# Three reorderings in a transformer block kernel: an early subtraction, a routing exponential, and one slot's output

**Trace summary.** One profiled execution on the slowest core, in us unless ns is written; L12 is line 12 of the kernel. 1 busy time (PEld: TensorE's weight loads), 2 busy tenths in 40 slices (PEclk: granted clock), 3 DMA queues, 4 the chain that ended last, 5 costly groups with the idle time before them and its releaser, 6 DMA issues.

```text
span 316.2 us, 5074 instructions; the slowest of 8 cores (313.3 to 316.2 us)
## 1 busy us (share of the span) xinstructions
PE 297.9 (94%) x1638; PEld 232.8 (74%) x1638; DVE 238.8 (76%) x594; ACT 195.1 (62%) x404; POOL 145.0 (46%) x140
## 2 busy tenths in 40 slices
PE   8879998999999989889899999998999999999995
PEld 5557785887887866466677777766776669999994
DVE  4679899879788897987778878803548538898674
ACT  2545654363775433589558866799879875565451
POOL 2455655461111125522446865888556741361032
PEclk9999999999999999999799999999999999999999
DMA  4993513630206201103000300000000040001600
GB/s 151 277 309 87 180 38 67 182 98 1 69 0 147 54 0 37 30 4 66 1 2 0 69 0 1 2 2 0 2 1 2 21 113 4 0 2 27 127 0 19
DMA packets 11098, 17.35 MB, mean 55 GB/s; under 512 B 2048, under 2 KB 6592, under 8 KB 10816
## 3 DMA queue, kind: packets, MB, share of 16 engines
q1 hardware_dynamic: 10080, 16.58, 19.7%
q10 hardware_dynamic: 992, 0.44, 0.5%
HBM read 14.56 MB, written 0.33 MB: 47 GB/s over the span
## 4 chain that ended last, share of the span: by engine, by line
PE 60%; DVE 18%; ACT 10%; issue 4%; DMA 3%; POOL 3%; SPq 1%; POOLq 0%; ACTq 0%; DVEq 0%
PE ps L969 5%; PE ps L974 5%; PE ps L970 5%; PE ps L1157 4%; DVE h_lo_f L844 4%; PE ps L1044 4%; PE ps L1188 4%; PE ps L1192 4%; PE ps L1189 4%; PE ps L1130 4%; PE ps L1158 4%; PE ps L1132 4%; PE ps L1131 4%; DVE ps L796 3%; DMA w_last_f<-in_w_last 3%
## 5 line engine op out<-in xcount | busy, mean ns | idle before, releaser
L505 POOL TENSOR_TENSOR probs_lo<-probs,probs_hi 128x512 fp32r<-128x512 f32 (+1 forms) x69 | 80.3, 1174 | 52.8 <-ACT probs_hi L590 26.7
L578 ACT ACTIVATE h_hi_f<-ps 128x512 fp32r<-128x512 f32 (+1 forms) x128 | 61.9, 490 | 63.8 <-PE ps L974 63.4
L844 DVE SCALAR_TENSOR_TENSOR h_lo_f<-ps,h_hi_f 128x512 fp32r<-128x512 f32 (+1 forms) x128 | 69.5, 551 | 16.2 <-ACT h_hi_f L578 15.8
L589 ACT ACTIVATE probs<-ps 128x512 f32<-128x512 f32 x80 | 44.8, 560 | 27.3 <-PE ps L1162 12.6
L590 ACT ACTIVATE probs_hi<-ps 128x512 fp32r<-128x512 f32 x80 | 44.7, 559 | 0.0
L796 DVE CUSTOM_DVE_ANT_0 ps<-ps,mask_q 128x512 f32<-128x512 f32 (+1 forms) x64 | 39.5, 652 | 3.8 <-PE ps L1044 3.6
L1044 PE MATMUL ps<-k_twice,q_both 128*128 128x512 f32 (+1 forms) x96 | 30.8, 395 | 1.6 <-DVE neg_max L796 0.9
L1157 PE MATMUL ps<-q_both,k_twice 128*128 128x512 f32 x80 | 30.6, 383 | 1.4 <-ACT probs_hi L590 1.3
L1188 PE MATMUL ps<-probs_hi,v_hi 128*66 128x512 f32 x80 | 31.3, 391 | 0.0
L928 POOL TENSOR_TENSOR acc_f<-acc_f,shared 128x512 f32<-128x512 f32 x10 | 13.2, 1319 | 38.3 <-DVE shared L864 38.3
L1158 PE MATMUL ps<-q_max,k_low 65*128 65x512 f32 x80 | 30.0, 375 | 0.0
(11 more groups left out here) (212 smaller groups left out, 714.8 us busy)
## 6 DMA issues: line engine op xcount, KB each, us to landing
gate_all<-gate_rows SPq DMA_DIRECT2D x8, 512.0 KB, 5.9
w_later<-in_w SPq DMA_DIRECT2D x8, 256.0 KB, 7.7
q_max<-q_both SPq DMA_DIRECT2D x4, 512.0 KB, 4.7
gate_all<-gate_rows SPq DMA_DIRECT2D x8, 256.0 KB, 6.9
raw<-in_w SPq DMA_DIRECT2D x7, 256.0 KB, 7.6
w_last_f<-in_w_last SPq DMA_DIRECT2D x7, 256.0 KB, 9.6
raw<-in_wq SPq DMA_DIRECT2D x1, 512.0 KB, 6.3
shared<-in_wo SPq DMA_DIRECT2D x1, 512.0 KB, 3.7
```

What stands on the lines that cost most here:

```text
L505: ops.tensor_tensor(now.probs_lo[:, n % ATT_LAG, some], now.probs[:, n % ATT_LAG, some], now.probs_hi[:, n % ATT_RING, some].bitcast(F32), ...
L578: nc.scalar.activation(now.h_hi[c // HALVES][:, ring(m), 0:width], hidden_bank(m)[:, 0:width], ACT.Relu).then_inc(relu_done, 1)
L589: nc.scalar.activation(now.probs[:, n % ATT_LAG, some], bank[SCORE_BANKS[n % 2]][:, some], ACT.Exp, scale=SCALE)
L844: nc.vector.scalar_tensor_tensor(out=now.h_lo[c // HALVES][:, ring(m), 0:width], in0=hidden_bank(m)[:, 0:width], scalar=0.0, in1=now.h_hi[ ...
```

**Starting point.**

| what | value |
|---|---|
| median of 3 runs | 318.95 us (318.36 to 319.01) |
| profiled execution | 318.45 us, span 316.2 us on core 3 |
| spans of cores 0 to 7 | 315.6, 315.1, 316.1, 316.2, 313.5, 316.1, 313.3, 314.2 us |
| mean granted TensorE clock, cores 0 to 7 | 0.992, 0.989, 0.995, 0.995, 1.0, 0.995, 1.0, 1.0 |
| granted clock from 150 to 160 us | 0.83 on cores 0, 2, 3, 5; 1.00 on cores 1, 4, 6, 7 |
| busy on core 3: TensorE / VectorE / ScalarE / GpSimd | 297.9 (94%) / 238.8 (76%) / 195.1 (62%) / 145.0 us (46%) |
| chain that ended last | TensorE 60%, VectorE 18%, ScalarE 10% |

**Computes.**

```python
x = x + 0.5 * ffn(layernorm(x), Wr, W1, b1, W2, b2)
x = x + attn(layernorm(x), Wq, Wk, Wv, Wo)      # 16 heads, 4 KV heads, head size 64
x = x + 0.5 * ffn(layernorm(x), Wr, W1, b1, W2, b2)

def ffn(x, Wr, W1, b1, W2, b2):                 # 8 experts, 512 hidden, top 2
    probs = softmax(x @ Wr)
    top_v, top_i = top_k(probs, 2)
    gates = top_v / sum(top_v)
    cw = sum(gates[:, :, None] * one_hot(top_i, 8), axis=1)
    for e in range(8):
        out += cw[:, e:e+1] * (relu(x @ W1[e] + b1[e]) @ W2[e] + b2[e])
```

**Modification.** Three edits. VectorE subtracts `w1_last` from columns 128 to 511 of expert 0's first weight matrix after it has made xT's lower part, not ahead of it. ScalarE takes the routing exponential at stage 7 of a chunk's routing, not at stage 4 (stage 8 reads it). The four finishing items of slot 0 are placed at steps 12, 14, 14 and 15 of attention, not 11, 13, 13 and 14. `values` of step 11, the first that overwrites `oT`, waits on ScalarE for "out" of slot 0 both before and after.

```diff
-FINISH = ([STEP_AT + 11, STEP_AT + 13, STEP_AT + 13, STEP_AT + 14],
+FINISH = ([STEP_AT + 12, STEP_AT + 14, STEP_AT + 14, STEP_AT + 15],
           [STEP_AT + 28, STEP_AT + 30, STEP_AT + 30, STEP_AT + 32],
...
-                elif what == "route" and x[1] == 4:
+                elif what == "route" and x[1] == 7:
 
                     act.wait_ge(shift_ready, x[0] + 1)
                     tiles = slice(0, CHUNKS[x[0]])
...
                 nc.vector.tensor_tensor(now.w[0][e][1][:, FIRST], w1_raw(0)[:, FIRST], now.w[0][e][0][:, FIRST].bitcast(F32),
                                         ALU.subtract).then_inc(first_lower, 1)
-                reduce_w1(dve, nc.vector, 0, REST)
                 return
...
         def dve_other_weights(dve):
 
+            reduce_w1(dve, nc.vector, 0, REST)
             dve.wait_ge(w1_upper, 1)
```

**Forecast.** It took TensorE to bound the kernel where slot 0's finishing items move. Wait 1.0 plus clock 1.56 gave 2.6 us on the slow cores, all else 0: 318.95 - 2.6 = 316.35, predicted 316.4 us, range 315.2 to 318.3.

**After the run.** Faster: a run takes 0.63% less time than it did.

The changed kernel takes 316.68 us (median of 4 runs, 316.28 to 316.95), where the kernel before takes 318.65 us beside it (318.32 to 319.01). The ratio is 0.9937, with a 95% interval of 0.9919 to 0.9955: 2.0 us less, with 1.4 to 2.6 us inside the interval. The spans of all eight cores average 313.5 us over the four runs.

A forecast was written before the change was run, and what follows sets the result against it.

The forecast's parts named there:

- the wait: Ahead of slot 0's sums: TensorE's 1.00 us wait for ScalarE goes, counted as 1.0 us on every core.
- the clock: Matmuls from slot 0's sums to the first spread: slow cores gain another 1.56 us at full clock; likely, not sure.
- The output product a step later, which makes ScalarE wait: Before ScalarE copies values 11: it waits about 1.9 us, but TensorE needs the exponential only two steps later; counted 0.
- The subtraction of the weight's last row after xT's lower part: Start: first product's third pass 0.5 us forward, weight rest 0.6 us back, both absorbed by GpSimd's weight-transfer wait; 0.
- The routing exponential three stages later: Routing: ScalarE waits for VectorE at one place, but TensorE waits there for VectorE itself; counted 0.
- from one core's gain to the time of the slowest core: Cores 0, 2, 3, 5 gain 2.6 us, the slowest among them; core 1 gains 1.0 and ends about level.

**Why the prediction was right, and where a term was off.**

The forecast was 316.4 us, 2.6 us less than the 318.95 us that three runs of the kernel before had given, from one place alone: slot 0's sums. The kernel takes 316.68 us, 2.0 us less than the 318.65 us of the kernel before beside it. The place and the two terms were right; one small term was missing, and so was the step from one core to the slowest of eight.

**The main cause.** TensorE no longer stands empty ahead of the transposes of slot 0's row sums. Before, it waited 1.00 us there for ScalarE to take the last group's sums, and on four of the eight cores of the profiled execution the clock fell behind that hole to its lower level, 1.2 GHz, with 512-column matmuls at 0.63 us and not 0.39. With the slot's finishing items one step later TensorE first does a step of attention whose operands are ready. In the stretch from slot 1's maxima transpose to slot 2's, a core that lost the clock went from 34.4 to 31.6 us, and a core that kept it from 32.9 to 31.6. With slot 0's four items moved and nothing else changed the kernel took 316.91 us where the kernel before took 319.28 us beside it: the whole gain.

**The two terms, wait and clock: right, and measured apart.** The forecast had 1.0 us for the wait and 1.56 us for the clock. When the wait was filled with eight products that nobody needs, and not removed, the kernel took 317.74 us for 319.28, all cores kept the clock, and the stretch took 32.8 us on all of them: 34.4 - 32.8 = 1.6 us is the clock. With the sums alone a step later the stretch took 31.8 us: 32.8 - 31.8 = 1.0 us is the wait. When a wait of 0.84 us was put back into the changed kernel, the time rose to 318.89 us and three of eight cores lost the clock again. Whether the hole would bring the clock down without the 16 small transposes behind it was not run. The Trainium skill, page "TensorE: Matmul & The Clock Gate", section "What's actually happening", says that the gate's observation runs on freely, so that the same kernel meets it in a different phase from run to run. The trace agrees in this: eight cores had the same order and the same hole, and four of them show 0.83 of the clock from 150 to 160 us, four 1.00. Why it is these four is not shown.

**The output product a step later, which makes ScalarE wait: counted 0, worth 0.25 us with the spreads.** The forecast looked at ScalarE, which now waits for the product (1.62 us, forecast about 1.9), and rightly found that TensorE doesn't feel it. It didn't look at VectorE. At the old step VectorE has no peaks left and waits 1.38 us for the product (1.32 with only the sums moved), falls behind with the next peaks, and TensorE waits 0.33 us for a bank; at the new step VectorE waits 0.33 us and that wait of TensorE is gone. With the sums moved and the rest in place the stretch took 31.8 us, with all four items moved 31.6. The spreads moved along, so the share of the product alone is argued from these waits. Together the slow cores gained 34.4 - 31.6 = 2.8 us in the stretch, where 2.6 was forecast.

**The subtraction of the weight's last row after xT's lower part: 0 forecast, none seen in the time, but not absorbed everywhere.** The forecast brought the first product's last pass forward and pushed the second product back. Both shifts came as forecast on core 3: the first product's last pass 0.5 us nearer to its first, the second product 0.6 us further off. The second product now even waits 1.11 us, and in the kernels with this edit three of eight cores have a clock of 0.50 from 12 to 14 us, which before showed on one. The forecast had both absorbed by the wait for a weight transfer. That holds where there is such a wait, and four of eight cores show none in the profile before: GpSimd comes to its subtraction (L570) straight from its instruction ahead, which waits for ScalarE, and ScalarE first makes the upper part of the pushed-back weight rest. On core 0 the first product starts at 8.34 us in both kernels, and the subtraction at 11.65 before and at 11.94 after: 0.3 us are passed on. But the core that ends last was one with the wait in every profiled execution of the eight kernels, and with this edit alone the kernel took 319.01 us, ratio 1.0008 (0.9989 to 1.0026). What that subtraction's start sets is kept: from there to slot 1's maxima transpose the cores need 126.9 us on the mean before and 127.0 us after.

**The routing exponential three stages later: 0 forecast, 0 found** (319.31 us for 319.28 with it alone, ratio 1.0002, 0.9984 to 1.0020).

**The step that was off: from one core's gain to the time of the slowest core.** The forecast took 2.6 us off the slow cores and kept one of them the slowest; of the others it looked only at core 1. But the time is that of whichever core is last. A core that had kept its clock had only 1.3 us to gain, and the start of the GpSimd subtraction in the first steps, which a core doesn't make up for later, differs by up to 2.7 us between the cores of one execution. In the profiled execution after, core 6 is last, at 314.5 us: it had kept its clock before (32.86 us in the stretch, 31.57 after), and its subtraction starts at 13.24 us, before at 11.19. The four cores that had lost the clock end at 313.3 to 313.9.

On the mean of the cores the gain is what the stretch gives: 2.8 us on four cores and 1.3 on four make 2.1, and with slot 0's items moved alone the mean span fell from 315.35 to 313.30 us on one chip. The time, that of the slowest core, fell by more there, 2.4 us; in all four profiled kernels whose TensorE waits ahead of the sums, the core that ends last is one that lost the clock. How much of the 0.6 us between forecast and measured gain is this, and how much is the scatter of few runs, stays open. The interval of the ratio reaches to 2.6 us, and the kernel before gave 318.65 us in the four runs beside the changed one, but 319.28 and 319.73 in 25 and 18 runs beside the others, while the three kernels with the sums moved and no wait took 316.68, 316.91 and 317.10.

That 316.4 lies only 0.3 us from 316.68 is in part luck: the missing 0.25 us and the step to the slowest core err in opposite directions, and a fourth run of the kernel before took 0.3 us off the median from which the forecast subtracts.

**What to carry to other kernels.**

Where an in-order engine comes to a small item whose operand another engine has only just begun to make, a step of ready work ahead of it hides the wait, and on TensorE the wait may cost more than its length: look at the matmuls behind the hole and at the granted clock of every core. To tell the two prices apart, fill the hole with work that nobody needs. And measure a change between two instructions whose place in the order it leaves alone, on all cores: there 0.2 us can be read where the median of the slowest core moves by more than that from start to start.

**What the runs showed of the hardware.**

- A hole of 1.00 us ahead of 16 one-column transposes (1.12 us) was enough to bring the clock from 2.4 to 1.2 GHz on four of eight cores (on 13 of 24, counting all three kernels that have it), and one of 0.84 to 0.86 us on three of eight. The same transposes brought it down on none of eight cores behind a filled hole, and on none of 24 without a hole.
- The fall costs the same at the old and at the new step: 1.5 to 1.6 us of this stretch.
- With the later subtraction of the weight's last row, nine of 24 core profiles (three kernels) have the clock at 0.50 from 12 to 14 us, behind a hole of 1.1 us (1.7 on one core); of the kernels without it, four of 40 (0.50 to 0.66). It hardly shows in the time, as TensorE doesn't set the pace there.
- GpSimd's subtraction that needs the second expert's weight transfer (256 KB) starts at 11.2 to 12.6 us in the profile before, at 11.9 to 13.2 after, and at 11.5 to 14.2 with slot 0's items moved alone. On 36 of the 64 core profiles of the eight kernels it waits for the transfer; on the others it comes behind GpSimd's own work and shows no such wait. From there to slot 1's maxima transpose all 64 need 126.3 to 127.5 us, so a late start stays.
